# Attention over eight batches: a loop of four iterations, or one straight pipeline over 112 units

### What does this kernel compute?

```python
b, s, _ = hidden_states.shape
q = (hidden_states @ Wq.T).reshape(b, s, NH, HD).transpose(0, 2, 1, 3)
k = (hidden_states @ Wk.T).reshape(b, s, NKV, HD).transpose(0, 2, 1, 3)
v = (hidden_states @ Wv.T).reshape(b, s, NKV, HD).transpose(0, 2, 1, 3)
...
scores = jnp.einsum('bhqd,bhkd->bhqk', q, k) / jnp.sqrt(jnp.float32(HD)).astype(q.dtype)
causal = jnp.triu(jnp.full((s, s), -jnp.inf, dtype=scores.dtype), k=1)
scores = scores + causal
attn = jax.nn.softmax(scores.astype(jnp.float32), axis=-1).astype(q.dtype)
out = jnp.einsum('bhqk,bhkd->bhqd', attn, v)
```

### What does the change do?

The loop is gone: UNITS runs over all 8 batches (112 units), the program is written out once over all of them, and there is one barrier and clearing at the end. k_rows and v_keys keep two batches, taken in turns; the keys of batch b + 1 are loaded when batch b - 1 has been used up, with one semaphore for even and one for odd batches, which now count on. Each unit place has its own semaphore for the reloaded queries. The maxima of the last six units are followed by none. The body of the block is otherwise that of before, indented one level less.

```diff
-STEP_B = 2
+KEY_RING = 2
...
-        keys_loaded = [sem("next_step_keys_loaded"), sem("second_batch_keys_loaded")]
-        next_loaded = sem("next_step_rows_loaded")
-        unit_loaded = [sem(f"next_unit{u}_loaded") for u in range((STEP_B - 1) * GROUPS * QT + AHEAD)]
+        keys_loaded = [sem("even_keys_loaded"), sem("odd_keys_loaded")]
+        unit_loaded = [sem(f"unit{u}_queries_loaded") for u in range(GROUPS * QT)]
...
-        UNITS = [(g, t) for e in range(STEP_B) for t in range(QT) for g in range(GROUPS)]
+        UNITS = [(g, t) for b in range(B) for t in range(QT) for g in range(GROUPS)]
...
-        for u in range(AHEAD, LAST):
+        for u in range(NU):
             t = unit(u)[1]
             MAX_OPS[u] = [(u, i, c, p) for i in range(-(-width[t] // P)) for c in range(key_chunks(t, i))
                           for p in range(1 if packed(t, i) else 2)]
 
         place = [began[first_step[u]] for u in range(NU + 1)]
-        place += [place[NU] + place[u] for u in range(1, AHEAD + 1)]
-        complete = {u: place[u + 1] - place[AHEAD] for u in range(AHEAD, LAST)}
+        complete = {u: place[u + 1] - place[AHEAD] for u in range(AHEAD, NU)}
...
-        with nc.Fori(0, B // STEP_B) as step:
-            with nc.Block(no_gpsimd_drain=True) as block:
...
+        with nc.Block(no_gpsimd_drain=True) as block:
...
+                def reload(u):
+                    g, t = UNITS[u]
+                    sp.wait_ge(s_ready, GH * first_step[u + 1])
+                    load_queries(sp, u // BU + 1, g, t, unit_loaded[u % BU])
+
+                load_keys(sp, 1, 1, keys_loaded[1])
+                for _, kind, u in transfers:
+                    if kind == 0:
+                        maximum_rows(sp, u, AHEAD)
+                    else:
+                        if u + BU < NU:
+                            reload(u)
+                        store(u)
+                        b, last = divmod(u + 1, BU)
+                        if last == 0 and b + 1 < B:
+                            sp.wait_ge(p_used, first_step[u + 1])
+                            load_keys(sp, b + 1, (b + 1) % KEY_RING, keys_loaded[(b + 1) % KEY_RING])
...
-                    load_keys(sp, STEP_B * step + 1, 1, keys_loaded[1])
-                    for _, kind, u in transfers:
-                        if kind == 0:
-                            maximum_rows(sp, u, AHEAD)
-                        else:
-                            reload(u)
-                            store(u)
-                        if (kind, u) == (1, BU - 1):
-                            sp.wait_ge(p_used, first_step[BU])
-                            load_keys(sp, (STEP_B * step + STEP_B) & (B - 1), 0, keys_loaded[0])
...
-                    sp.wait_ge(next_loaded, 16 * (NU - len(unit_loaded)) * Q_LOADS)
...
+                    if len(op) == 4 and op[0] >= BU and op == MAX_OPS[op[0]][0]:
+                        b, n = divmod(op[0], BU)
+                        pe.wait_ge(unit_loaded[n], 16 * b * Q_LOADS)
+                        pe.wait_ge(keys_loaded[b % KEY_RING], 16 * ((b + 1) // KEY_RING) * KV_LOADS)
...
-            clear_step()
...
+        clear_step()
```

More of the change, by code:

```diff
@@ L668, in attention @@
         q_rows = sbuf("q_rows", [P, GROUPS, GKV, S], BF16)
-        k_rows = sbuf("k_rows", [P, STEP_B, GROUPS, S], BF16)
-        v_keys = sbuf("v_keys", [P, STEP_B, GROUPS, KB, GKV * VW], F32)
+        k_rows = sbuf("k_rows", [P, KEY_RING, GROUPS, S], BF16)
+        v_keys = sbuf("v_keys", [P, KEY_RING, GROUPS, KB, GKV * VW], F32)
         masks_f32 = sbuf("masks_f32", [P, MASKS, P], F32)
@@ L742, in attention @@
         o_stored = [sem(f"out{r}_stored") for r in range(O_RING)]
-        step_sems = [*keys_loaded, next_loaded, *unit_loaded, max_ready, max_used, chain, split_ready, rows_copied, *rows_set,
+        step_sems = [*keys_loaded, *unit_loaded, max_ready, max_used, chain, split_ready, rows_copied, *rows_set,
                      s_ready, p_ready, p_masked, p_used, o_ready, o_copied, *o_stored]
@@ L767, in key_chunks @@
             return -(-min(S, begin[t] + (i + 1) * P) // TILE)
-        LAST = NU + AHEAD
         def unit(u):
-            return UNITS[u % NU]
+            return UNITS[u]
         def packed(t, i):
@@ L794, in attention @@
         timed = []
-        for u in range(AHEAD, LAST):
+        for u in range(AHEAD, NU):
             n = len(MAX_OPS[u])
@@ L804, in attention @@
         order = [op for ops in slots_at for op in ops]
-        first_order = [op for u in range(NU, LAST) for op in MAX_OPS[u] + [(u,)]]
-        transfers = [(turn_place(u), 0, u) for u in range(AHEAD, LAST)] + [(place[u + 1] + TURN_AFTER, 1, u) for u in range(NU)]
+        first_order = [op for u in range(AHEAD) for op in MAX_OPS[u] + [(u,)]]
+        transfers = [(turn_place(u), 0, u) for u in range(AHEAD, NU)] + [(place[u + 1] + TURN_AFTER, 1, u) for u in range(NU)]
         transfers.sort()
@@ L839, in maximum_products @@
                 last = nc.tensor.matmul(max_scores[to:to + m, n % M_RING, v, 0:keys], q_rows[rows, g, p, q0:q0 + m],
-                                        k_rows[rows, (u // BU) % STEP_B, g, k0:k0 + keys], start=True, stop=not diagonal)
+                                        k_rows[rows, u // BU % KEY_RING, g, k0:k0 + keys], start=True, stop=not diagonal)
             if diagonal:
@@ L923, in _ @@
                 for n, op in enumerate(first_order):
-                    maximum_products(pe, op, n, NU)
+                    maximum_products(pe, op, n, 0)
             @block.vector
             def _(dve):
-                maximum_reductions(dve, first_order, NU)
+                maximum_reductions(dve, first_order, 0)
             @block.sync
@@ L934, in _ @@
                         load_queries(sp, 0, g, t, rest_in)
-                for u in range(NU, LAST):
-                    maximum_rows(sp, u, NU)
+                for u in range(AHEAD):
+                    maximum_rows(sp, u, 0)
                 sp.wait_ge(rest_in, 16 * (BU - AHEAD) * Q_LOADS)
-                for u in range(LAST - 2, LAST):
-                    sp.wait_ge(rows_set[u % 2], rows_by(u, NU))
+                for u in range(AHEAD - 2, AHEAD):
+                    sp.wait_ge(rows_set[u % 2], rows_by(u, 0))
@@ L940, in attention @@
         clear_step()
-        with nc.Fori(0, B // STEP_B) as step:
-            with nc.Block(no_gpsimd_drain=True) as block:
[L944 to L948, removed]
-                        for s in range(GH):
[L950 to L958, removed]
-                    load_keys(sp, STEP_B * step + 1, 1, keys_loaded[1])
-                    for _, kind, u in transfers:
-                        if kind == 0:
-                            maximum_rows(sp, u, AHEAD)
-                        else:
-                            reload(u)
-                            store(u)
-                        if (kind, u) == (1, BU - 1):
-                            sp.wait_ge(p_used, first_step[BU])
-                            load_keys(sp, (STEP_B * step + STEP_B) & (B - 1), 0, keys_loaded[0])
[L970 to L973, removed]
-                    sp.wait_ge(next_loaded, 16 * (NU - len(unit_loaded)) * Q_LOADS)
[L976 to L1034, removed]
-                            n = GH * k + GKV * p + v
-                            if n >= S_RING:
-                                pe.wait_ge(p_ready, n - S_RING + 1)
-                            rows = slice(HALF * v, HALF * v + HEAD_ROWS + MAX_PARTS)
-                            nc.tensor.matmul(scores[0:keys, n % S_RING, o:width[t]],
-                                             k_rows[rows, u // BU, g, j * P:j * P + keys],
-                                             q_rows[rows, g, p, begin[t] + o:begin[t] + width[t]],
-                                             start=True, stop=True).then_inc(s_ready, 1)
-                    def ends(k):
-                        return k + 1 == first_step[STEPS[k][0] + 1]
-                    def outputs(k, part):
-                        u, j = STEPS[k]
-                        g, t = UNITS[u]
-                        o = max(0, j * P - begin[t])
-                        keys = min(P, S - j * P)
-                        if part == 0:
-                            pe.wait_ge(p_ready, GH * (k + 1))
-                            if k in DIAGONAL:
-                                pe.wait_ge(p_masked, 2 * (DIAGONAL.index(k) + 1))
-                            if j == 0 and u >= 1:
-                                pe.wait_ge(o_copied, u)
-                        middle = max(o, width[t] // 2)
-                        lo, hi = ((o, middle), (middle, width[t]))[part]
-                        if lo < hi:
-                            for s in range(GH):
-                                v = s % GKV
-                                last = nc.tensor.matmul(out_acc[VW * s:VW * s + VW, lo:hi],
-                                                        v_keys[0:keys, u // BU, g, j, v * VW:(v + 1) * VW],
```

(155 more changed lines are left out.)

### Where does the old version spend its time?

One profiled execution on the slowest core, in us unless ns is written; L12 is line 12 of the kernel. 1 busy time (PEld: TensorE's weight loads), 2 busy tenths in 40 slices (PEclk: granted clock), 3 DMA queues, 4 the chain that ended last, 5 costly groups with the idle time before them and its releaser, 6 DMA issues. The chain is left out here.

```text
span 4898.8 us, 107374 instructions
## 1 busy us (share of the span) xinstructions
PE 4348.9 (89%) x42932; PEld 1507.2 (31%) x42932; DVE 3948.0 (81%) x4623; ACT 3562.8 (73%) x7175; POOL 593.1 (12%) x1086
## 2 busy tenths in 40 slices
PE   8888883899999989999999899999989999998793
PEld 2333331233333323333333233333323333333222
DVE  3445455799999979998998799899979998998675
ACT  3444440688888878888888788788878888887671
POOL 1222221100010011001000110110011001000220
PEclk9999995899999989999999899999989999999895
DMA  4333323100010010001000100100010001000424
GB/s 131 95 97 102 89 72 88 37 8 8 10 36 9 6 37 11 8 7 39 9 6 6 40 10 7 34 13 7 6 37 11 8 6 39 8 8 9 110 72 111
DMA packets 140593, 177.13 MB, mean 36 GB/s; under 512 B 27588, under 2 KB 114940, under 8 KB 139308
## 3 DMA queue, kind: packets, MB, share of 16 engines
q1 hardware_dynamic: 137340, 165.31, 12.5%
q10 hardware_dynamic: 2736, 4.76, 0.3%
HBM read 103.46 MB, written 65.65 MB: 35 GB/s over the span
## 5 line engine op out<-in xcount | busy, mean ns | idle before, releaser
L881 DVE TENSOR_REDUCE part_max<-max_scores 128x2 f32<-128x1024 f32 (+3 forms) x3096 | 3228.6, 1102 | 369.4 <-PE max_scores L839 269.9
L1009 ACT ACTIVATE probs<-scores 128x512 f32<-128x512 f32 (+4 forms) x6272 | 2997.6, 538 | 544.2 <-PE scores L1039 435.5
L1063 PE MATMUL out_acc<-probs,v_keys 128*32 128x256 f32 (+2 forms) x23424 | 1788.6, 377 | 0.0
L839 PE MATMUL max_scores<-k_rows,q_rows 48*128 48x512 bf16 (+5 forms) x6416 | 1147.3, 370 | 186.2 <-DVE part_max L881 116.0
L1039 PE MATMUL scores<-q_rows,k_rows 50*128 50x512 bf16 (+4 forms) x6272 | 1215.8, 354 | 92.2 <-ACT probs L1009 44.3
L989 POOL TENSOR_SCALAR_AFFINE_SELECT probs<-probs 128x256 f32<-128x256 f32 (+1 forms) x832 | 334.5, 402 | 3419.5 <-ACT probs L1009 3417.6
L839 PEld LDWEIGHTS max_scores<-k_rows,q_rows 48*128 48x128 bf16 (+1 forms) x6416 | 303.1, 94 | 1298.0 <-DVE part_max L881 760.5
L1063 PEld LDWEIGHTS out_acc<-probs,v_keys 128*32 128x32 f32 x23424 | 463.0, 108 | 735.8 <-issue 619.2
L1039 PEld LDWEIGHTS scores<-q_rows,k_rows 50*128 50x128 bf16 x6272 | 469.6, 94 | 434.5 <-ACT probs L1009 225.6
L568 ACT ACTIVATE gate<-gate_ps,b_sb 128x448 f32<-128x448 f32 x252 | 148.1, 631 | 290.0 <-PE gate_ps L481 268.8
L846 PE MATMUL max_scores<-masks_sb 64*128 64x128 bf16 (+2 forms) x3424 | 219.7, 207 | 0.0
(11 more groups left out here) (121 smaller groups left out, 2206.4 us busy)
## 6 DMA issues: line engine op xcount, KB each, us to landing
q_terms_dram<-q_st SPq DMA_DIRECT2D x168, 112.0 KB
q_rows<-q_terms_dram SPq DMA_DIRECT2D x180, 96.0 KB, 2.2
v_keys<-v_blocks_dram SPq DMA_DIRECT2D x18, 832.0 KB, 9.6
v_blocks_dram<-v_st SPq DMA_DIRECT2D x24, 512.0 KB, 3.7
x_taps<-in_x SPq DMA_DIRECT2D x96, 116.0 KB, 2.8
k_rows<-k_terms_dram SPq DMA_DIRECT2D x36, 306.0 KB, 6.9
k_terms_dram<-k_st SPq DMA_DIRECT2D x168, 56.0 KB
h_dram<-h SPq DMA_DIRECT2D x28, 224.0 KB, 1.9
```

The costliest lines, as they stand in the source:

```text
L839: last = nc.tensor.matmul(max_scores[to:to + m, n % M_RING, v, 0:keys], q_rows[rows, g, p, q0:q0 + m], k_rows[rows, (u // BU) % STEP_B, g, ...
L881: nc.vector.tensor_reduce(part_max[0:m, u % 2, i, :, p, c], max_scores[0:m, n % M_RING, :, 0:keys], AX_X, ALU.max).then_inc(max_used, 1)
L1009: nc.scalar.activation(probs[0:keys, k % P_RING, s, o:width[t]], scores[0:keys, (GH * k + s) % S_RING, o:width[t]], ACT.Exp, scale=float(H ...
L1063: last = nc.tensor.matmul(out_acc[VW * s:VW * s + VW, lo:hi], v_keys[0:keys, u // BU, g, j, v * VW:(v + 1) * VW], probs[0:keys, k % P_RING ...
```

### How fast was the old version?

| what | value |
|---|---|
| profiled execution, its own time | 4900.63 us |
| its span in the trace | 4898.8 us |
| instructions executed | 107374 |
| PE busy | 4348.9 us (89%) |
| DVE (VectorE) busy | 3948.0 us (81%) |
| ACT (ScalarE) busy | 3562.8 us (73%) |
| POOL (GpSimd) busy | 593.1 us (12%) |
| maxima, DVE L881, x3096 | 3228.6 us busy, 369.4 us idle before |
| exponentials, ACT L1009, x6272 | 2997.6 us busy, 544.2 us idle before |
| granted TensorE clock, mean of the span | 0.951 |

### What happened to the run time?

New time over old: 0.983, so faster.

The changed kernel took 4817.4 us (median of 4 runs, 4812.0 to 4824.2) against 4900.5 us: 83 us less, a ratio of 0.983 (95% interval 0.982 to 0.984).

The account below looks back on a forecast made before the run. In the attention stage TensorE was taken as the fullest engine, so time goes with its stream. From 4900.4 us, 65 for the joins and 7 for the unused maxima came off: 4828 us, 4812 to 4844 in 8 of 10 cases.

Parts of the forecast that it names:

- three joins: Between the four attention iterations: pipeline drains and TensorE's clock halves, 21.6 us each; removing them saves about 65 us.
- the second term: End of the last iteration: leaving out row maxima for six units that nobody uses saves an estimated 7 us.
- The rival: Attention code four times as long, instructions late everywhere: 0.06 us at 1568 key steps, 94 us, giving 4922; slower 0.03.

### Why was the prediction right, and which term was mis-sized?

The forecast was 4828 us, between 4812 and 4844; measured were 4817.4 us. The direction and both mechanisms were right, three joins and the useless maxima at the end; the gain was 83 us where I had summed up 72, and most of what was missing is in the second term.

**The main cause** is that three places are gone where the loop stopped all engines. They account for 61.4 us of it in the two traces: the batch behind such a join took 464.6, 463.2 and 463.4 us before and takes 444.7 us now, and the batch ahead of it ended 1.2 to 1.8 us late. The times say the same in three steps. The kernel before took 4901.2 us; with its loop merely written out, all stops and barriers kept, 4876.7; as a single pipeline that still computes the useless maxima, 4834.4; without those, 4819.0. So the loop itself was 24.5 us, the stops 42.3 and the maxima 15.4. The first two together, 66.8 us, are a little more than the 61.4 at the joins, as they hold the loop's entry and its end too. The prediction had 65 us, from one iteration less twice a batch with no stop at either end, 911.2 - 2 x 444.8 us. That batch was read rightly, 444.7 us after; the first join was merely the dearest of the three: 21.8 us by its iteration less two such batches, against 19.8 (without a clock dip of 4.5 us in that iteration) and 19.9.

**What a join was made of**, for the first one: the last unit drained 1.2 us late; 5.6 us from its output copy to the first barrier, for copy, stores and their landing; 3.2 us for two barriers and 40 clearings one after another; 4.3 us until TensorE's first product; about 1 us to fill the pipeline again; and 5 to 6 us because TensorE ran at 1.2 GHz behind it, 4.6 of them in the second and third unit. Only the jump and the clock were tested one by one; the drain, the stores, the barriers and the clearings are read from the trace, and no run took one of them out alone.
- The jump back: with the loop merely written out four times and all barriers kept, the first product came 0.1 us behind the barrier instead of 4.3, and the kernel took 24.5 us less. About 16 us of these lie at the three joins; the two profiled executions differ by only 18.7 us, so some 6 us stayed unlocated. In the gap between barrier and first product the instruction queues moved 0.07 MB in the kernel before, and nothing in the written-out one. The Trainium skill, page "Runtime: NRT & Kernel Launch", section "Instruction fetch mechanics", says that a taken branch to code outside the instructions at hand has to fetch them before the engine goes on; the 4.2 us that go with the loop agree.
- The clock: at the first join TensorE was idle for 13.3 us and was then granted 0.50 for 19 us. With products filled into the idle stretch, in two kernels with more and fewer of them, the clock was at 1.00 past one join of three, and there the first three units took 5.1 us less than in the kernel without those products, where TensorE was at half clock for them, with the keys being loaded just as hard (DMA share 0.95 to 1.04). The kernel's time did not change by it (4878.6 and, with fewer such products, 4877.4 against 4876.7 us), as the clock fell again at the other two joins and the products delayed the barrier. So the 5 us are shown by rows of one join in each of the two kernels, and not by a time. The Trainium skill, page "TensorE: Matmul & The Clock Gate", "Part 1: The HAM clock gate", names the two states of 1.2 and 2.4 GHz, set by how busy the engine has been; the two levels in the trace, 0.50 and 1.00, agree.

**The term that was mis-sized** is the second one, the maxima of six units at the end of the last iteration that nobody used. I gave them 7 us; leaving them out brings 15.4 us by the times (with them put back alone the changed kernel took 4834.4 us instead of 4819.0) and 16.7 us by the trace. The step that was wrong took ScalarE's busy share in an 8 us stretch, 7.19 of 8 us, as what it could reach "nearly without maxima". The same row has VectorE busy with them for 6.85 of the 8 us, nearly as full as in the stretch before it (57.6 of 63), so they were not gone there at all. Where the maxima are gone, ScalarE is busy 13.76 of 14 us, and over the last unit it ran for 44 us without a pause in the execution where the clock stayed up. The useless work lay in the last 76 us, and for the first 63 of these, with ScalarE busy at 51.0, a share of 0.98 in place of 0.90 gives 52 us, 11 us less instead of 6. The same estimate takes about 4 us off the remaining 13, where ScalarE was busy 8.95; some 2 us of the 16.7 stay unlocated.

**The sum.** 61.4 us of the joins by the traces and 15.4 of the maxima by the times make 76.8 of 83.1. The rest is shown in part: behind the last output copy the first barrier came after 3.7 us instead of 5.6, now that no rows of maxima and no reload of queries stand ahead of the last store, and there are 33 semaphores to clear instead of 40 (1.9 instead of 2.7 us). A clock dip of 4.5 us in the kernel before belongs to its profiled execution and not to the change: another execution of the single pipeline had one too.

**The rival** that the four times longer code would stall everywhere, 94 us, did not happen. With the loop written out and nothing else changed the kernel was 24.5 us faster and not slower, and apart from the clock dips all units away from the joins take the same time to about 0.3 us, 12.48, 23.44, 23.02, 31.75 us and so on, in loop and straight code alike. Instructions came from memory in the loop as well, 5.65 MB by the page before and 5.54 MB after.

### What carries over to other kernels?

- Price a loop's end by periods, not by its gap: the interval of one iteration less that of the same work where nothing stops. Here the gap on TensorE showed 13.3 us and the join cost 20 to 22, since the drain lay ahead of it and a refilling pipeline at a halved TensorE clock behind it.
- When work on one engine is taken away, ask what the engine left over can reach, from a stretch where the work is really absent, and look in the same row at the engine that does that work. Here it was still busy 6.85 of 8 us, and the gain came out as 7 us for 15.
- If the code of a loop can be written out, that alone saves the jump, 4.2 us at each join here; most of the price was the stop itself, 42.3 of 66.8 us.

### What did the hardware show that I had not expected?

- Behind a stop TensorE stayed at half clock for long although it was busy: 19.80 of 21 us busy from 1797 to 1818 us at a mean of 0.55. At the second join of the kernel with 128x512 products filled in one behind the other it was back sooner: 0.61 over the 4 us from 2690, 0.96 over the next 4. There no long idle stretch lay ahead of it, so what made the difference is open.
- The clock also halves without any stop. At the start of a batch, where the units are small, it fell in some executions and not in others, for 4.5 us each (the single pipeline with the maxima put back had it at one of its seven joins). In units 448 queries wide it dipped for 1.2 to 1.4 us. The single pipeline's times spread over 12 us, 4812.0 to 4824.2, and the low mean clocks go with the long times (0.962 or 0.963 up to 4816.3 us, 0.960 or 0.961 above). Dips are therefore part of the spread; the rest of it stays open. The work ahead of the attention may hold some, as the first output copy behind it came between 889.4 and 894.5 us in the traces of these kernels.
